# Last batch's tokens to the first expert pair by one-hot products, the pair's other rows loaded after the seventh batch's scatters

## What was changed

The table gets 640 more slots. Tokens of the last batch whose slot lies in the first pair are scattered to these; all other rows go where they went. For the tokens themselves VectorE makes eight one-hot tiles (four token tiles by two experts) from the slot numbers, and TensorE multiplies the last batch's tokens in SBUF by them into the two PSUM banks of the first pair's input; the rows of the first seven batches are added to these banks by products with the identity, from a load that waits for the first 28 scatters. The pair's `rest` is loaded then too, and the 640 new slots' columns are loaded after the last four scatters and merged into it: GpSimd adds them, and VectorE takes the smaller token number. The second pair's rows wait for all scatters. VectorE splits the first pair's weights without a wait for the scatters, and the second pair's after the input; the fillers between are fewer.

```diff
@@ -53,11 +53,12 @@
     EPS_RMS = 1.1920929e-07
     EPS_LN = 1e-05
     NOWHERE = 1 << 20
-
-    C_X1, C_GB, C_TOK, C_PROB, ROW = D, 2 * D, 3 * D, 3 * D + 1, 3 * D + 2
+    NROW = NSLOT + PS
+
+    C_X1, C_GB, C_PROB, C_TOK, ROW = D, 2 * D, 3 * D, 3 * D + 1, 3 * D + 2
     SA, CA, GA, SB, CB, GB = range(6)
 
-    disp_d = nc.dram_tensor("dispatched_rows", [NSLOT, ROW], f32, kind="Internal").ap()
+    disp_d = nc.dram_tensor("dispatched_rows", [NROW, ROW], f32, kind="Internal").ap()
 
     ctx = ExitStack()
     with ctx:
...
@@ -192,12 +194,17 @@
         rank = sb("rank", [P, NJ])
         sl_a = sb("sl_a", [P, NJ])
         sl_o = sb("sl_o", [P, NJ])
-        slot = sb("slot", [P, NB, NJ], i32)
+        slot_f = sb("slot_f", [P, NJ])
+        near = sb("near", [P, NJ])
 
 
         yw = junk[:, 0:NS, :]
         x_tiles = x_all[:, :, :, :].rearrange("p b j d -> p (b j) d")
         fin = [x_tiles[:, n * NS:(n + 1) * NS, :] for n in range(RING)]
+        x_flat = x_all[:, :, :, :].rearrange("p b j d -> p (b j d)")
+        hot = x_flat[:, 0:NJ * PS].rearrange("p (j s) -> p j s", j=NJ)
+        rest_near = x_flat[:, RING * NS * D:RING * NS * D + NS * (ROW - D)].rearrange("p (n c) -> p n c", n=NS)
+        slot_no = wmod[:, :, :].rearrange("p m d -> p (m d)")[:, 0:PS].bitcast(i32)
 
 
         rows = sb("rows", [P, NB, NJ, ROW])
...
@@ -233,10 +240,12 @@
              "psm_done", "prob_done", "cand_done", "best_done", "oh_done",
              "seen_done", "rank_ps", "rk_done", "rank_done", "sl_done", "slot_done", "gb_in")]
         pool_past = sem("pool_past")
-        last_sent = sem("last_sent")
         ek_done, shift1_done = sem("ek_done"), sem("shift1_done")
         w1h_done, w1l_done, xth_done = sem("w1h_done"), sem("w1l_done"), sem("xth_done")
         x1_out, scattered = sem("x1_out"), sem("scattered")
+        last_scattered, slot_no_done, slot_f_done, near_done = [
+            sem(n) for n in ("last_scattered", "slot_no_done", "slot_f_done", "near_done")]
+        hot_done, near_in, rest_merged = sem("hot_done"), sem("near_in"), sem("rest_merged")
         w1_in = [sem(f"w1_in{n}") for n in range(RING)]
         w2_in = [sem(f"w2_in{n}") for n in range(RING)]
         hin_in = [sem(f"hin_in{n}") for n in range(RING)]
...
@@ -392,7 +401,7 @@
                 sp.dma_start(x_all[:, b, :, :], x_v[:, b, :, :]).then_inc(x_in[b], 16)
             sp.wait_ge(pool_setup, 8)
             disp_v = disp_d.rearrange("(n p) c -> p n c", p=P)
-            for q in range(NPAIR):
+            for q in range(NPAIR + 1):
                 sp.dma_start(disp_v[:, q * NS:(q + 1) * NS, :],
                              blank[:, :].unsqueeze(1).to_broadcast([P, NS, ROW])).then_inc(blank_out, 16)
 
...
@@ -422,7 +431,7 @@
                 sp.wait_ge(x1_done, b + 1)
                 sp.dma_start(out_d[b, :, :].rearrange("(j p) d -> p j d", p=P),
                              rows[:, b, :, C_X1:C_X1 + D]).then_inc(x1_out, 16)
-            sp.wait_ge(scattered, 16 * NB * NJ)
+            sp.wait_ge(scattered, 16 * (NB - 1) * NJ)
 
             def slots_of(i):
                 return disp_d[i * PS:(i + 1) * PS, :].rearrange("(n p) c -> p n c", p=P)
...
@@ -442,13 +451,17 @@
                 sp.dma_start(rest[i % RING][:, :, :], slots_of(i)[:, :, D:ROW]).then_inc(rest_in[i % RING], 16)
 
             load_h2(0)
+            load_rest(0)
+            sp.wait_ge(last_scattered, 16 * NJ)
             load_h2(1)
+            sp.dma_start(rest_near, slots_of(NPAIR)[:, :, D:ROW]).then_inc(near_in, 16)
             sp.wait_ge(x1_out, 16 * NB)
             for i in range(NPAIR):
                 if i + 2 < NPAIR:
                     load_w1(i + 2)
                     load_w2(i + 2)
-                load_rest(i)
+                if i >= 1:
+                    load_rest(i)
                 if i + 2 < NPAIR:
                     load_h2(i + 2)
             for n in range(RING):
...
@@ -485,6 +498,11 @@
                 pool.tensor_tensor(hsq[:, :], hT[b % NHT][:, :], hT[b % NHT][:, :], ALU.mult
                                    ).then_inc(hsq_done, 1)
 
+            def number_slots():
+
+                pool.wait_ge(mod_ps, 3)
+                pool.iota(slot_no, pattern=[[1, PS]], base=0, channel_multiplier=0).then_inc(slot_no_done, 1)
+
             def count_seen(b):
 
                 after(pool, oh_done, b)
...
@@ -494,7 +512,7 @@
 
             def scatter(b):
                 if b == 0:
-                    pool.wait_ge(blank_out, 16 * NPAIR)
+                    pool.wait_ge(blank_out, 16 * (NPAIR + 1))
                     pool.wait_ge(gb_in, 16 * NB)
                 after(pool, prob_done, b)
                 after(pool, h2_done, b)
...
@@ -502,12 +520,10 @@
                 for j in range(NJ):
                     pool.indirect_dma_start(
                         out=disp_d, out_offset=bass.IndirectOffsetOnAxis(ap=slot[:, b, j:j + 1], axis=0),
-                        in_=rows[:, b, j, :], in_offset=None, bounds_check=NSLOT - 1,
-                        oob_is_err=False).then_inc(scattered, 16)
-                    if b == NB - 1:
-                        pool.sem_inc(last_sent, 1)
-
-            squares(0); normalize1(pool, 1); squares(1); weigh_sums(pool, 0)
+                        in_=rows[:, b, j, :], in_offset=None, bounds_check=NROW - 1,
+                        oob_is_err=False).then_inc(scattered if b < NB - 1 else last_scattered, 16)
+
+            squares(0); normalize1(pool, 1); squares(1); number_slots(); weigh_sums(pool, 0)
             squares(2); silu(pool, 0); squares(3); normalize1(pool, 4); squares(4)
             normalize1(pool, 5); squares(5); weigh_sums(pool, 3); silu(pool, 2); count_seen(0)
             normalize1(pool, 6); scatter(0); squares(6); normalize1(pool, 7); silu(pool, 3)
...
@@ -517,8 +533,19 @@
             scatter(5); count_seen(6); scatter(6); scatter(7)
 
             pool.wait_ge(x1_out, 16 * NB)
-            pool.wait_ge(scattered, 16 * NB * NJ)
+            pool.wait_ge(scattered, 16 * (NB - 1) * NJ)
+            pool.wait_ge(last_scattered, 16 * NJ)
             pool.drain()
+
+            def merge_rest():
+
+                tok = C_TOK - D
+                pool.wait_ge(rest_in[0], 16)
+                pool.wait_ge(near_in, 16)
+                pool.tensor_tensor(rest[0][:, :, 0:tok], rest[0][:, :, 0:tok], rest_near[:, :, 0:tok], ALU.add
+                                   ).then_inc(rest_merged, 1)
+
+            merge_rest()
 
             last_token = pool.to_reg(NTOK - 1)
 
...
@@ -868,8 +895,27 @@
                 dve.tensor_scalar(sl_o[:, :], rank[:, :], float(CAP), float(NOWHERE), ALU.is_gt, ALU.mult
                                   ).then_inc(sl_done, 1)
                 dve.wait_ge(sl_done, b + 1)
-                dve.scalar_tensor_tensor(slot[:, b, :], sl_a[:, :], float(NE * CAP - 1), sl_o[:, :],
-                                         ALU.add, ALU.add).then_inc(slot_done, 1)
+                if b < NB - 1:
+                    dve.scalar_tensor_tensor(slot[:, b, :], sl_a[:, :], float(NE * CAP - 1), sl_o[:, :],
+                                             ALU.add, ALU.add).then_inc(slot_done, 1)
+
+            def last_slots(b):
+
+                dve.scalar_tensor_tensor(slot_f[:, :], sl_a[:, :], float(NE * CAP - 1), sl_o[:, :],
+                                         ALU.add, ALU.add).then_inc(slot_f_done, 1)
+                dve.wait_ge(slot_f_done, 1)
+                dve.tensor_scalar(near[:, :], slot_f[:, :], float(PS), float(NSLOT), ALU.is_lt, ALU.mult
+                                  ).then_inc(near_done, 1)
+                dve.wait_ge(near_done, 1)
+                dve.tensor_tensor(slot[:, b, :], slot_f[:, :], near[:, :], ALU.add).then_inc(slot_done, 1)
+
+            def hot_slots():
+
+                dve.wait_ge(slot_no_done, 1)
+                for e in range(2):
+                    for j in range(NJ):
+                        dve.tensor_scalar(hot[:, j, e * CAP:(e + 1) * CAP], slot_no[:, e * CAP:(e + 1) * CAP],
+                                          slot_f[:, j:j + 1], None, ALU.is_equal).then_inc(hot_done, 1)
 
             dve.memset(eps[:, 0:1], EPS_LN)
             dve.memset(eps[:, 1:2], 1e-06)
...
@@ -948,7 +994,7 @@
             silu(dve, 7); gate_u(7); aggregate2(6); top_value(5); top_expert(5); shift2(6)
             top_prob(5); residual(7); slots(5); stats2(7); modulate2(dve, 6); aggregate2(7); shift2(7)
             top_value(6); top_expert(6); slots(6); top_prob(6); top_value(7); top_expert(7)
-            top_prob(7); slots(7)
+            top_prob(7); slots(7); last_slots(7); hot_slots()
 
             def w1_low(i):
                 after(dve, w1h_done, i)
...
@@ -969,9 +1015,19 @@
                 dve.tensor_tensor(xtl[i % 2][:, :], ps_xt, xth[i % 2][:, :].bitcast(f32), ALU.subtract
                                   ).then_inc(xt_done, 1)
 
+            def merge_tokens():
+
+                tok = C_TOK - D
```

(45 more changed lines are left out.)

## The computation

```python
h = _layernorm(x) * (1 + ca) + sa
x = x + ga * attention(h, w_qkv, w_swiglu, w_out)      # per batch
h = _layernorm(x) * (1 + cb) + sb
# router and experts, over all 8 * 512 tokens s
gate_logits = tokens @ gate_w.T
top1  = argmax(gate_logits)                            # expert of a token
ranks = cumsum(one_hot(top1), axis=0) - 1              # its place there
mask  = one_hot(top1) * (ranks < capacity)             # capacity 320
dispatch = einsum('sec,sd->ecd', sec_mask, tokens)
h = gelu(einsum('ecd,edf->ecf', dispatch, w1))         # 128 -> 512
expert_out = einsum('ecf,efd->ecd', h, w2)             # 512 -> 128
out = einsum('sec,ecd->sd', combine_weights, expert_out)
x = x + gb * out
```

## Baseline

| what | value |
|---|---|
| device time, median of 3 | 218.26 us (217.01 to 219.07) |
| profiled execution, time and span | 217.01 us, 217.0 us |
| TensorE busy (PE) | 192.2 us (89%) |
| VectorE busy (DVE) | 153.2 us (71%) |
| ScalarE busy (ACT) | 145.0 us (67%) |
| GpSimd busy (POOL) | 113.8 us (52%) |
| scatters to the table, 32 (L503) | 32.2 us of GpSimd, 1006 ns each |
| scatters to the output, 40 (L529) | 43.2 us of GpSimd, 1080 ns each |
| loads of `hin`, of `rest` | 320 KB and 645 KB each, median 7.5 and 6.4 us to landing |

### Its profile

The page is one execution under the profiler, slowest core; times in us unless marked ns, Lnnn a source line. Parts: engine busy times, 40 slices in busy tenths (PEclk is TensorE's granted clock), DMA queues, the critical chain, the costliest instruction groups (busy, mean ns, idle before and its releaser), DMA issues.

```text
span 217.0 us, 4034 instructions
## 1 busy us (share of the span) xinstructions
PE 192.2 (89%) x1177; PEld 155.3 (72%) x1177; DVE 153.2 (71%) x476; ACT 145.0 (67%) x425; POOL 113.8 (52%) x139
## 2 busy tenths in 40 slices
PE   6999599999999979999988749999999999999930
PEld 4789377788879759775665414888878889788830
DVE  3657999999999999999996407156847668485430
ACT  4494868999999979987756641574855848555300
POOL 6311504431387828577767760002754378487774
PEclk9788999999999999999999996999999999999996
DMA  5999999507905013114453216999879585321000
GB/s 149 285 343 360 355 360 309 222 5 215 270 21 177 0 53 147 48 73 138 161 186 119 99 65 159 362 358 357 277 254 283 168 268 157 85 100 46 31 30 20
DMA packets 37284, 38.60 MB, mean 178 GB/s; under 512 B 2591, under 2 KB 31334, under 8 KB 37264
## 3 DMA queue, kind: packets, MB, share of 16 engines
q1 hardware_dynamic: 33936, 31.29, 46.1%
q0 software_dynamic: 3328, 7.07, 9.1%
HBM read 19.19 MB, written 18.95 MB: 176 GB/s over the span
## 4 chain that ended last, share of the span: by engine, by line
PE 59%; DVE 17%; issue 8%; POOL 7%; ACT 4%; DMA 2%; POOLq 1%; SPq 0%; DVEq 0%
PE bank L1280 14%; PE bank L1266 11%; PE bank L1039 5%; POOL out_dram L529 4%; PE bank L1083 3%; PE bank L1109 3%; PE bank L1057 3%; PE bank L1092 2%; PE bank L1078 2%; PE bank L1094 2%; PE bank L1050 2%; DVE kvsum L780 2%; PE bank L1327 2%; PE bank L1237 2%; DVE rows L804 2%
## 5 line engine op out<-in xcount | busy, mean ns | idle before, releaser
L529 POOL DMA_INDIRECT out_dram<-x_all,rest x40 | 43.2, 1080 | 42.2 <-DVE x_all L985 23.8
L503 POOL DMA_INDIRECT dispatched_rows<-rows,slot x32 | 32.2, 1006 | 16.0 <-issue 9.0
L709 ACT ACTIVATE HT<-bank 128x320 f32<-128x320 f32 x64 | 28.0, 438 | 10.2 <-PE bank L1266 9.8
L1280 PE MATMUL bank<-HT,w 128*128 128x320 f32 x112 | 32.4, 432 | 0.0
L1280 PEld LDWEIGHTS bank<-HT,w 128*128 128x128 f32 x112 | 20.6, 189 | 6.7
L1266 PE MATMUL bank<-xth,w1h 128*128 128x320 f32 x64 | 22.6, 353 | 0.2 <-DVE xtl L961 0.2
L955 DVE TENSOR_TENSOR w1l<-w,w1h 128x1024 fp32r<-128x1024 f32 x8 | 16.1, 2022 | 7.4 <-DMA dispatched_rows<-rows,slot 7.4
L1004 DVE COPY OT<-bank 128x320 f32<-128x320 f32 x14 | 6.9, 492 | 18.5 <-PE bank L1280 18.5
L1266 PE MATMUL bank<-xth,w1l 128*128 128x320 f32 x64 | 19.8, 309 | 0.0
L1266 PE MATMUL bank<-xtl,w1h 128*128 128x320 f32 x64 | 19.8, 309 | 0.0
L560 ACT ACTIVATE junk<-bank 128x128 f32<-128x128 f32 x64 | 16.5, 288 | 1.5 <-PE bank L1039 1.3
(11 more groups left out here) (172 smaller groups left out, 494.1 us busy)
## 6 DMA issues: line engine op xcount, KB each, us to landing
w<-in_L_ffn_w_dram SPq DMA_DIRECT2D x16, 512.0 KB, 7.6
dispatched_rows<-blank SPq DMA_DIRECT2D x8, 965.0 KB, 13.2
rest<-dispatched_rows SPq DMA_DIRECT2D x8, 645.0 KB, 6.4
hin<-dispatched_rows SPq DMA_DIRECT2D x7, 320.0 KB, 7.5
x_all<-in_L_attn_x_dram SPq DMA_DIRECT2D x8, 256.0 KB, 5.2
rows<-gb_row SPq DMA_DIRECT2D x8, 256.0 KB, 3.8
out_dram<-rows SPq DMA_DIRECT2D x8, 256.0 KB, 3.2
out_dram<-x_all,rest POOLq DMA_INDIRECT x40, 2.3
```

The lines of the kernel that those rows point to most:

```text
L503: pool.indirect_dma_start(out=disp_d, out_offset=bass.IndirectOffsetOnAxis(ap=slot[:, b, j:j + 1], axis=0), in_=rows[:, b, j, :], in_offse ...
L529: pool.indirect_dma_start(out=out_d.rearrange("b t d -> (b t) d"), out_offset=bass.IndirectOffsetOnAxis(ap=rest[i % RING][:, n, C_TOK - D: ...
L709: act.activation(HT[e][:, f, :], ps_h[c % HB][:, 0:CAP], ACT.Gelu_apprx_tanh).then_inc(h_done, 1)
L1280: last = pe.matmul(ps_o[e], w2[i % RING][:, e, f, :], HT[e][:, f, :], start=(f == 0), stop=(f == NF - 1))
```

## Timing with the edit

New time over old: 0.9893, so faster.

| | before | after |
|---|---|---|
| median of 4 runs | 218.66 us (217.01 to 219.17) | 215.81 us (214.71 to 218.94) |
| ratio, 95% interval | | 0.9893 (0.9847 to 0.9938) |
| ten more runs, against 19 of before | 217.81 us (215.65 to 220.22) | 216.34 us (214.97 to 218.08) |
| their ratio, 95% interval | | 0.9968 (0.9914 to 1.0023) |

A forecast was written before the change was run, and what follows sets the result against it. A serial chain of scatters, load and fillers was taken to bound the kernel before the first expert product, then TensorE nearly to the end. Sum: 218.26 - 4.95 = 213.3 us, range 211.5 to 216.0.

The forecast's parts named there:

- The path to the first product lost the last batch's scatters: First expert product: its start no longer needs batch eight's scatters and moves from 136.0 to about 131.05 us.
- The term: Start of the first expert product: 4.95 us earlier, the only gain subtracted from 218.26 us.
- VectorE's eight compares: Compares of 128x320 on VectorE before it splits the weights: about 4.0 us, from 123.8 to 127.8.
- The clock stays up: TensorE before the first expert product: no longer idle over the scatters, so two fillers run at full clock, not 0.66.
- So an earlier start should reach the end nearly whole: From the first expert product to within a few us of the end: TensorE is the limit; start moves 4.95 us.
- the second pair's tile: Loaded only after the last four scatters land, needed about 5.5 us after the start; might give back some gain.
- The strongest way to no gain: GpSimd's output queue: if its 5.78 us wait before the third pair's send follows unmoved transfers, the end stays, 219 us.
- VectorE beside the last scatters may stretch them: Last four scatters: VectorE works beside them and may lengthen them, giving back some gain; no size given.
- the ninth blank fill: An added fill, said to lie off the path to the first expert product; no size given.

## Review

### Why the forecast had the direction, but not the size

What sets the outcome: the early load of the first expert pair starts the experts 4.16 us sooner, and 2.5 us of that do not reach the end. About half of these are lost where ScalarE waits for the third pair's weights, half in GpSimd's queue of output sends. With the early load put back behind all scatters, and the rest of the change kept, the kernel took 222.17 us against 218.50 before, so nothing else in the change gives a gain without it. The forecast was a gain of 4.95 us, to 213.3 us; measured were 2 to 3 us in the first comparison (215.81 against 218.66) and 1.5 us in the second (216.34 against 217.81). Counted behind the fifth batch's first scatter (the mark), which takes out the variation of the front, the end of the span is 1.6 to 1.8 us earlier.

- **The path to the first product lost the last batch's scatters: right.** The product starts 24.44 us after the mark and not 28.60. The term was 4.95 and is 4.16: the load is issued 4.7 us sooner and not 5.1, and from there to the product it takes 5.96 us and not 5.38. The first half's products with the identity, which add to the bank and no longer transpose into an empty one, take 1.0 us to the cast where 0.5 had been allowed. Luck had a part in how near it came: VectorE's eight compares took 2.79 us and not the 4.0 allowed, but the products that wait for them took 4.54 us on TensorE, and so ended 21.2 us after the mark where 20.9 had been forecast. The tile had landed by then, so TensorE's own work and not the load sets the start now.
- **The clock stays up: right in the stretch it was said of.** From 131 to 136 us it was 0.66 and is 1.00, and the fillers, two now and three before, cost 1.45 us instead of 3.90. The Trainium skill, "TensorE: Matmul & The Clock Gate", section "What's actually happening", says that the gate follows how busy the array has been recently; the traces agree in part: the 0.66 stood behind 3.38 us of idle TensorE, 0.61 behind 4.10 us with the first pair's load put back, and the 1.00 behind none, but the kernel before without GpSimd's two drains kept 1.00 behind 2.87 us of idle TensorE. There the stretch from the first load's issue to the product took 4.40 us instead of 5.38, so an estimate from these two is that 1 us of the 4.16 is the clock's.
- **"So an earlier start should reach the end nearly whole": this is the step that failed**, at two places. TensorE was taken for the limit to the end; of the 4.16 us, 2.90 reached VectorE's last result and 1.63 the last send.
- **First, 1.2 us at the third pair's weights.** The change puts a new load of 645 KB, and the wait for the last scatters, which land later than before, ahead of these weights in the SyncE queue. They are issued 26.8 us after the mark and not 24.7, land 6.11 us after their issue, ScalarE waits 1.3 us for them, and a step of the second pair that took 4.89 us takes 6.10. The step is the one from the transposes of the second pair's tile to the next transposes. With the new load issued behind the weights these landed after 4.2 us, ScalarE did not wait and the step took 4.90 us. The forecast had named the second pair's tile as what could come late; it came in time, the weights behind it did not.
- **Second, 1.3 us in GpSimd's queue of output sends.** VectorE's last result comes 2.90 us sooner, the last send 1.63. In the kernel before the last twenty sends already left back to back, and the last one started 5.0 us after its data were ready. GpSimd's first send of the second pair is still 2.6 us sooner; then one send is stretched to 2.57 us where it was 1.63, since it now falls at the start of VectorE's weight split, and the third pair's first, which the drain holds until that run of sends has landed, is 1.65 us sooner. With both drains taken out of both kernels the last result and the last send moved by the same 2.37 us. With the drains out and the new load behind the weights, product and last send were 76.84 us apart, and 76.57 in the kernel before without drains, so the two places account for all but 0.27 us of the loss.
- **The strongest way to no gain was half of what happened.** It named the output queue, and gave as reason that its wait of 5.78 us follows transfers that do not move. The queue was right. The wait is that of a drain, it went when the drain was taken out, and it does follow transfers: in every trace with drains GpSimd goes on 1.27 to 1.28 us after the last send ahead of the drain has landed. What was wrong is that they do not move: that send landed 62.8 us after the mark before and 61.2 after, 1.65 us sooner, and the next send moved with it. The time did not fall by that (217.92 us without the drains against 217.81 with them, in the kernel before), as the last fifteen sends need 18.9 us and the end after the last one grew from 3.16 to 4.53 us.
- **VectorE beside the last scatters may stretch them: right.** The weight split, free of its wait now, holds one scatter for 1.89 us instead of 0.97. By the Trainium skill, "SBUF — State Buffer", section "Who interferes with whom", a VectorE instruction with two inputs in SBUF contends with a GpSimd instruction that reads SBUF, and whoever comes second waits. The trace agrees: a send or scatter issued during the split ends 0.8 us behind the split's end (the split at 129.95 and the scatter at 130.75; 163.63 and the send at 164.43). In the other order, in the run with the new load behind the weights, the merge on GpSimd held a VectorE instruction of 0.17 us for 2.84 us.

The late landing of the last scatters has two parts, 2.6 us together. The last scatter starts 0.94 us later after the mark, as the one ahead of it is stretched by 0.92 us, and it takes 3.78 us to land instead of 2.15. The second part comes with the early loads: in the five traces that have them ahead of this scatter its landing took 2.90 to 4.11 us, in the three that do not 2.15 to 2.17, one of which has a stretched scatter too (1.58 us).

What stays open: where in the loads' way to the SBUF the scatter is held up, and what the ninth blank fill and the numbering of the slots cost, which were not run by themselves.

### What to carry to other kernels

Before an earlier start is booked at the end, look at every engine's last stretch for a run of instructions with nothing but issue gaps between them: such a queue, here twenty sends of 1.28 us, takes in a shift of its input until its own first instruction shifts too. A wait moved off one chain is still ahead of everything else in its queue, so list what is issued behind it and when each of those is needed. A drain ties a queue to the landing of its own transfers, so these belong to the path of whatever stands behind it. And where the start of a kernel varies from run to run, count from a mark behind the variation; here two traces of one kernel agreed within 0.3 us behind it, where medians of ten runs did not resolve 1.5.

### What the runs showed of the hardware

- A drain on GpSimd behind indirect sends ended 1.27 to 1.28 us after the last of them had landed, ten times in five traces. Its cost went with that landing: 5.64 to 6.49 us where the send took 5.3 to 6.2 us to land, 2.54 to 2.57 us where it took 2.2 to 2.3. Without drains the span ended 4.48 to 4.56 us behind the start of the last send, with them 3.16 to 3.27.
- The last scatter landed 2.15 to 2.17 us after its start where no load of the first pair was under way, and 2.90 to 4.11 us where one was.
- An indirect DMA on GpSimd of 0.97 us took up to 2.74 us when it began just after a VectorE subtraction with two SBUF inputs, and 0.97 us when it began 0.08 us before one (162.82 against 162.90 us in the kernel before).
- The dip of the clock to 0.50 moves: in one trace of the kernel before it lay in the fillers (131.4 to 133.4 us), in that of the kernel before without drains 8 to 14 us after the mark, and the first product came at nearly the same time, 28.60 and 28.38 us after it.
